# Long convolution, linear layer and routed low-rank product: scaled fp16 halves in place of fp32r halves in the linear layer

**Trace summary.** The page is one execution under the profiler, slowest core; times in us unless marked ns, Lnnn a source line. Parts: engine busy times, 40 slices in busy tenths (PEclk is TensorE's granted clock), DMA queues, the critical chain, the costliest instruction groups (busy, mean ns, idle before and its releaser), DMA issues.

```text
span 373.6 us, 7339 instructions
## 1 busy us (share of the span) xinstructions
PE 337.3 (90%) x2861; PEld 313.1 (84%) x2861; DVE 218.0 (58%) x544; ACT 79.3 (21%) x92; POOL 117.4 (31%) x88
## 2 busy tenths in 40 slices
PE   0033989999999999999999999999999999999996
PEld 0011889898989899998989898999989898989994
DVE  7999995576446634685657536665648543331421
ACT  2925234031222222030312222220302020201000
POOL 3749263234222514052502522160504132221300
PEclk9999999999999999999999999999999999999999
DMA  7908918473818182655629190836446371803011
GB/s 267 404 6 230 378 47 300 148 269 90 312 45 306 59 295 98 198 209 164 232 79 328 32 354 11 281 128 232 162 155 254 97 303 40 298 1 114 2 56 56
DMA packets 31625, 65.78 MB, mean 176 GB/s; under 512 B 6520, under 2 KB 7928, under 8 KB 31608
## 3 DMA queue, kind: packets, MB, share of 16 engines
q1 hardware_dynamic: 31608, 65.55, 50.0%
HBM read 56.07 MB, written 8.68 MB: 173 GB/s over the span
## 4 chain that ended last, share of the span: by engine, by line
PE 85%; DVE 12%; issue 1%; DMA 1%; DVEq 0%
PE lin L543 51%; PE conv L524 25%; PE lin L561 8%; DVE x_lo L745 1%; DVE phase L680 1%; DVE w_lo L752 1%; PE k_sum L503 1%; DVE sm_n L758 1%; DVE whole L678 1%; DVE sm_den L757 1%; DVE x_top L727 1%; DMA rate<-rates 1%; DVE ex_p L608 0%; PE z_turned L554 0%; DVE kern L719 0%
## 5 line engine op out<-in xcount | busy, mean ns | idle before, releaser
L543 PE MATMUL lin<-w_hi,y_hi 128*128 128x364 f32 x384 | 128.5, 335 | 0.0
L543 PE MATMUL lin<-w_lo,y_hi 128*128 128x364 f32 x384 | 126.4, 329 | 0.0
L543 PE MATMUL lin<-w_hi,y_lo 128*128 128x364 f32 x384 | 126.2, 329 | 0.0
L524 PE MATMUL conv<-x_hi,toep 128*128 128x256 f16 (+7 forms) x1024 | 102.0, 227 | 6.7 <-DVE x_lo L745 5.5
L524 PE MATMUL conv<-x_lo,toep 128*128 128x256 f16 (+7 forms) x512 | 95.4, 227 | 0.0
L399 POOL TENSOR_TENSOR y_lo<-y,y_hi 128x1024 fp32r<-128x1024 f32 x16 | 38.7, 2420 | 171.2 <-ACT y_hi L451 171.2
L524 PEld LDWEIGHTS conv<-x_hi,toep 128*128 128x128 f16 x1024 | 79.3, 98 | 12.0 <-DVE x_lo L745 6.4
L543 PEld LDWEIGHTS lin<-w_hi,y_hi 128*128 128x128 f32 x384 | 72.1, 188 | 0.4 <-issue 0.2
L543 PEld LDWEIGHTS lin<-w_lo,y_hi 128*128 128x128 f32 x384 | 72.3, 188 | 0.0
L543 PEld LDWEIGHTS lin<-w_hi,y_lo 128*128 128x128 f32 x384 | 72.2, 188 | 0.0
L608 DVE SCALAR_TENSOR_TENSOR y<-conv,unscale,mask 128x256 f32<-128x256 f32 x64 | 27.9, 479 | 47.9 <-PE conv L524 47.8
(11 more groups left out here) (134 smaller groups left out, 258.1 us busy)
## 6 DMA issues: line engine op xcount, KB each, us to landing
toep<-kernels SPq DMA_DIRECT2D x14, 2048.0 KB, 9.3
xc<-x_cols SPq DMA_DIRECT2D x16, 512.0 KB, 4.2
res<-x_rows SPq DMA_DIRECT2D x16, 512.0 KB, 9.3
out<-res SPq DMA_DIRECT2D x15, 512.0 KB, 2.8
toep<-kernels SPq DMA_DIRECT2D x8, 512.0 KB, 9.3
toep<-weights SPq DMA_DIRECT2D x2, 1092.0 KB, 7.1
w_late<-weights SPq DMA_DIRECT2D x2, 1092.0 KB, 10.7
swapped<-wave SPq DMA_DIRECT2D x12, 64.0 KB, 2.4
```

What stands on the lines that cost most here:

```text
L524: mm = pe.matmul(conv[h // 2][:, h % 2, d:BLOCKS], toep[:, u, part, h, d * P:(d + 1) * P], x[:, u, h, 0:n], start=(d == 0 and part == 0 an ...
L543: mm = pe.matmul(lin[c][:, 0:CH], first[:, u, k], second[:, k, c * CH:(c + 1) * CH], start=(k == 0 and first is y_hi and second is w_hi), ...
```

**Timings so far.**

- time, median of three (lowest, highest): 375.13 us (375.0, 375.65)
- span of the profiled execution: 373.6 us
- TensorE busy: 337.3 us (90%)
- VectorE busy: 218.0 us (58%)
- GpSimd busy: 117.4 us (31%)
- ScalarE busy: 79.3 us (21%)
- chain that ended last: linear matmuls / convolution / low-rank product: 51% / 25% / 8%

**Task.**

```python
# conditioning: causal convolution along the length, masked
K = 2.0 * einsum('hn,hnl->hl', Cs, exp(dtA[:, :, None] * arange(L))).real
y = irfft(rfft(K, 2 * L) * rfft(x * mask, 2 * L))[..., :L] + x * mask * D
y = y * mask
# linear layer and the low-rank product of the best gate
out = y @ W.T + b
scores = y @ gate_w.T + gate_b               # 4 ranks: 8, 16, 32, 64
final = y @ A[:r].T @ B[:, :r].T             # r of the largest score, weight 1
return x + out + final
```

**Change tried.** The weights are scaled by a power of two, found from the sum of their squares, and split into two fp16 halves: ScalarE squares all blocks and later writes `w_hi`, VectorE writes all of `w_lo`. `y` is scaled by a power of two for each group of kernels (`k_reach`, `scale_y`) and split into fp16 halves, `y_lo` now by VectorE; the scale is taken out again in `pick_rank` and in `finish`. The bias moves from GpSimd's addition into two rows of the low-rank product, whose second matmul now has 128 rows. The raw weights have a buffer of their own. In the order of the start, x of tile 0 comes ahead, and TensorE sums the squares ahead of its warm-up matmuls.

```diff
-        w_hi = sb("w_hi", [P, BLOCKS, COLS], F32R)
-        w_lo = sb("w_lo", [P, BLOCKS, COLS], F32R)
+        w_raw = sb("w_raw", [P, BLOCKS, COLS])
+        w_hi = sb("w_hi", [P, BLOCKS, COLS], F16)
+        w_lo = sb("w_lo", [P, BLOCKS, COLS], F16)
...
-        y_hi = sb("y_hi", [P, 2, BLOCKS, P], F32R)
-        y_lo = sb("y_lo", [P, 2, BLOCKS, P], F32R)
+        y_hi = sb("y_hi", [P, 2, BLOCKS, P], F16)
+        y_lo = sb("y_lo", [P, 2, BLOCKS, P], F16)
...
             for t in range(2):
-                sp.wait_ge(w_lo_set, 2 * t + 2)
                 for h in range(HT):
...
+            def square_w(k):
+
+                act.wait_ge(w_in[k // 2], 16)
+                act.activation(w_lo[:, k].bitcast(BF16), w_raw[:, k], ACT.Square, accum_out=w_squares[:, k:k + 1])\
+                    .then_inc(w_squares_set, 1)
+
             def split_w(k):
-                act.wait_ge(w_in[k // 2], 16)
-                act.activation(w_hi[:, k] if k < BLOCKS else b_hi[:], w_raw[k], ACT.Copy).then_inc(w_hi_set, 1)
+                if k == 0:
+                    act.wait_ge(w_scale_set, 1)
+                act.activation(w_hi[:, k], w_raw[:, k], ACT.Copy, scale=w_scale[:]).then_inc(w_hi_set, 1)
...
                 act.activation(z_parts[:], z_turned[:, 0:P], ACT.Copy).then_inc(z_hi_set, 1)
+                act.activation(z_high[0:HALF], z_turned[0:HALF, 0:P], ACT.Copy)
+                act.activation(z_high[HALF:P], bias_rows[HALF:P], ACT.Copy, scale=rescale[HALF:P, u:u + 1])\
+                    .then_inc(z_high_set, 1)
...
                 for c in (2, 0, 1):
                     w = Z0 if c == 2 else CH
-                    for rows, b in ((P, b_hi), (RMAX, b_lo)):
-                        mm = pe.matmul(lin[c][:, 0:w], z_parts[0:rows], b[0:rows, c * CH:c * CH + w],
+                    for z, b in ((z_parts, b_hi), (z_high, b_low)):
+                        mm = pe.matmul(lin[c][:, 0:w], z[:], b[:, c * CH:c * CH + w],
                                        start=False, stop=True, skip_group_check=True)
...
+            pe.wait_ge(w_square_set, 1)
+            pe.wait_ge(x_chain, 4)
+            pe.matmul(w_sum, ones[:], w_square[:], start=True, stop=True).then_inc(w_sum_done, 1)
 
             for _ in range(WARM_UP):
...
-                tt(w_lo[:, k], w_raw[k], w_hi[:, k].bitcast(F32), ALU.subtract).then_inc(w_lo_late_set, 1)
-
+                stt(w_lo[:, k], w_raw[:, k], w_scale[:], w_hi[:, k], ALU.mult, ALU.subtract).then_inc(w_lo_set, 1)
...
+            def split_y(t, u):
+                dve.wait_ge(y_hi_set, t + 1)
+                if later(t, 2):
+                    dve.wait_ge(lin_done[1], t - 1)
+                tt(y_lo[:, u], y[:].rearrange("p i h b -> p i (h b)"), y_hi[:, u], ALU.subtract).then_inc(y_lo_set, 1)
...
                 if isinstance(t, int) and t == 0:
+                    split_y(0, 0)
+                    for k in range(W_EARLY, BLOCKS):
+                        split_w(k)
                     take_kernels(1)
+                    split_b()
...
+                if known(t, TILES) and later(t, 1):
+                    split_y(t, u)
```

More of the change, by code:

```diff
@@ L59 @@
 KROW = P + LENGTH
-LENT = 4
 WARM_UP = 8
-W_POOL = 6
+HALF = RMAX
+LAST = 96
+W_EARLY = 3
 MAGIC = 12582912.0
@@ L115, in build @@
         mask = sb("mask", [P, BLOCKS, BATCH])
-        bias_all = sb("bias_all", [P, LENGTH])
         gate_bias = sb("gate_bias", [P, len(RANKS)])
@@ L140, in build @@
         k_scale = sb("k_scale", [P, TILES])
+        k_reach = sb("k_reach", [P, QUADS], BF16)
+        k_size = sb("k_size", [P, TILES])
+        k_unscale = sb("k_unscale", [P, TILES])
+        y_scale = sb("y_scale", [P, TILES])
+        y_unscale = sb("y_unscale", [P, TILES])
         k_parts = sb("k_parts", [P, QUADS, 2, STEP], F16)
         zeros = sb("zeros", [P, P], F16)
-        w_late = sb("w_late", [P, BLOCKS - LENT, COLS])
-        w_hi = sb("w_hi", [P, BLOCKS, COLS], F32R)
-        w_lo = sb("w_lo", [P, BLOCKS, COLS], F32R)
+        w_raw = sb("w_raw", [P, BLOCKS, COLS])
+        w_hi = sb("w_hi", [P, BLOCKS, COLS], F16)
+        w_lo = sb("w_lo", [P, BLOCKS, COLS], F16)
+        w_squares = sb("w_squares", [P, BLOCKS])
+        w_square = sb("w_square", [P, 1], BF16)
+        w_size = sb("w_size", [P, 1])
+        w_root = sb("w_root", [P, 1])
+        w_rec = sb("w_rec", [P, 1])
+        w_scale = sb("w_scale", [P, 1])
         b_hi = sb("b_hi", [P, LENGTH], F32R)
-        b_lo = sb("b_lo", [P, LENGTH], F32R)
+        b_low = sb("b_low", [P, LENGTH], F32R)
         xc = sb("xc", [P, 2, HT, BLOCKS, BATCH])
@@ L157, in build @@
         unscale = sb("unscale", [P, 2])
+        rescale = sb("rescale", [P, 2])
         toep = sb("toep", [P, 2, 2, HT, LENGTH], F16)
         y = sb("y", [P, BLOCKS, HT, BATCH])
-        y_hi = sb("y_hi", [P, 2, BLOCKS, P], F32R)
-        y_lo = sb("y_lo", [P, 2, BLOCKS, P], F32R)
+        y_hi = sb("y_hi", [P, 2, BLOCKS, P], F16)
+        y_lo = sb("y_lo", [P, 2, BLOCKS, P], F16)
         res = sb("res", [P, 2, LENGTH])
@@ L168, in build @@
         z_parts = sb("z_parts", [P, P], F32R)
+        z_high = sb("z_high", [P, P], F32R)
+        bias_rows = sb("bias_rows", [P, P])
         conv = [ctx.enter_context(nc.psum_tensor(f"conv{n}", [P, 2, BLOCKS, BATCH], F32)) for n in range(2)]
@@ L174, in build @@
         swapped_early = z_turned[:, P:P + HG * STEP].rearrange("p (h a) -> p h a", h=HG)
[L175 to L186, removed]
+        sums = ctx.enter_context(nc.psum_tensor("sums", [P, 8], F32))
+        x_sum, w_sum = sums[:, 0:2], sums[:, 2:3]
+        k_sums = ctx.enter_context(nc.psum_tensor("k_sums", [P, 512], F32))
+        k_sum = k_sums[:, 0:QUADS * P].rearrange("p (q j c) -> p q j c", q=QUADS, j=HT)
+        k_reach_sum = k_sums[:, QUADS * P:QUADS * P + QUADS]
+        b_raw, bias_raw = res[:, 1], res[:, 0]
+        rates_in, coefs_in, skip_in, len_in, b_in, bias_in, gate_in = map(
+            sem, ("rates_in", "coefs_in", "skip_in", "len_in", "b_in", "bias_in", "gate_in"))
+        w_in = [sem(f"w_in{k}") for k in range(0, BLOCKS, 2)]
         xc_in = [sem("xc_in0"), sem("xc_in1")]
@@ L219, in build @@
         w_lo_set = sem("w_lo_set")
-        w_lo_late_set = sem("w_lo_late_set")
+        w_squares_set, w_square_set, w_sum_done, w_scale_set = map(
+            sem, ("w_squares_set", "w_square_set", "w_sum_done", "w_scale_set"))
+        b_hi_set, b_low_set, bias_hi_set, bias_zeroed = map(
+            sem, ("b_hi_set", "b_low_set", "bias_hi_set", "bias_zeroed"))
+        k_reach_set, k_reach_done, y_scale_set = map(sem, ("k_reach_set", "k_reach_done", "y_scale_set"))
+        z_high_set, rows_set = sem("z_high_set"), sem("rows_set")
         x_top_set, x_sum_done, x_scale_set, x_hi_set, x_lo_set = map(
@@ L230, in build @@
         z_hi_set, z_lo_set = sem("z_hi_set"), sem("z_lo_set")
-        bias_set = sem("bias_set")
         res_set = sem("res_set")
@@ L262, in load_res @@
             def load_res(t, u):
-                if isinstance(t, int) and t == 1:
-                    sp.wait_ge(w_lo_set, W_POOL + 1)
+                if isinstance(t, int) and t == 0:
+                    sp.wait_ge(b_low_set, 2)
                 if later(t, 2):
@@ L302, in load_w @@
             def load_w(k):
[L304 to L308, removed]
+                sp.dma_start(w_raw[:, k:k + 2], weights[k:k + 2].rearrange("k p c -> p k c")).then_inc(w_in[k // 2], 16)
             sp.dma_start(rate[:], rates).then_inc(rates_in, 16)
             sp.dma_start(coef[:], coefs).then_inc(coefs_in, 16)
+            load_x(0, 0)
             load_w(0)
-            load_w(2)
             sp.wait_ge(skip_zeroed, 1)
@@ L316, in _ @@
                 sp.dma_start(skip_q[STEP * j:STEP * j + 1, :], skip[j:j + 1, :]).then_inc(skip_in, 16)
+            load_w(2)
             sp.wait_ge(consts_set, 1)
             sp.dma_start(bass.AP(scratch.tensor, 0, [[KROW, 2 * FEATURES], [1, P]]), zeros[:]).then_inc(pad_out, 16)
-            load_x(0, 0)
             load_w(4)
@@ L322, in _ @@
             load_w(6)
-            load_w(BLOCKS)
+            sp.dma_start(b_raw, lora_b).then_inc(b_in, 16)
             sp.dma_start(len_i[:], lengths.partition_broadcast(P)).then_inc(len_in, 16)
             sp.dma_start(gate_bias[:], gate_b.partition_broadcast(P)).then_inc(gate_in, 16)
+            sp.wait_ge(bias_zeroed, 1)
+            for row in (HALF, LAST):
+                sp.dma_start(bias_raw[row:row + 1], bias.partition_broadcast(1)).then_inc(bias_in, 16)
             store_kernels(0)
@@ L334, in _ @@
                     sp.dma_start(toep[:, t, :, h], src).then_inc(early[t][h], 16)
-            sp.dma_start(bias_all[:], bias.partition_broadcast(P)).then_inc(bias_in, 16)
             def step(i, t, u):
@@ L379, in _ @@
             pool.engine_nop().then_inc(consts_set, 1)
+            pool.memset(bias_raw[HALF:P], 0.0).then_inc(bias_zeroed, 1)
+            pool.memset(bias_rows[HALF:P], 0.0).then_inc(pool_chain, 1)
```

(148 more changed lines are left out.)

**Forecast.** From the first linear stage on, TensorE's matmuls were taken to set the time, and VectorE before it. 2.2 us x 16 = 35 us saved, 6 us lost: 375.1 - 35 + 6 = 346 us; predicted 346.5, 341 to 353 eight times in ten.

**Effect.** The edit saved 6.4% of the run time.

The changed kernel takes 351.51 us (351.18 to 352.15); the kernel before, on the same chip, 375.39 us. The ratio is 0.9361, with a 95% interval of [0.9347, 0.9375]. The execution profiled after took 352.15 us and has a span of 350.2 us, 23.4 us less than before.

The account below looks back on a forecast made before the run.

Parts of the forecast that it names:

- The low-rank product: Six low-rank matmuls a tile, 0.318 us each: with 128 rows in both, about 0.15 us apart, saving 1.0 us a tile.
- Fp16 instead of fp32r in the 72 linear matmuls: Linear stages on TensorE: start-to-start time falls from 0.168 to 0.152 us, saving 1.2 us a tile.
- The start: Before the first linear stage VectorE sets the pace; its longer queue moves that stage from 53.9 to about 60 us, 6 us lost.
- The cause of the late start: Ahead of the first linear stage: VectorE's added evictions and splits precede the reduction of the next x, on which TensorE waits.
- VectorE's slack: In each later tile VectorE has time to spare, so y_lo there is off the path.

**Why the prediction was right, and where it was mis-sized.**

The kernel became faster because every tile of TensorE's own work became 2.02 us shorter, 32.3 us in all, and it kept 23.9 us of that (375.39 to 351.51 us), because a longer queue on VectorE ahead of the first linear stage took about 8.6 us back: 6.16 us by the later start of that stage, 2.48 us by a lower clock behind the wait. The forecast of 346.5 us had a shorter low-rank product, shorter linear matmuls and a later start; it was 5 us too low.

- **The low-rank product** was to save 1.0 us a tile, because matmuls of 128 and of 64 rows in turn leave gaps. It saved 0.97 us: six matmuls went from 1.91 to 0.94 us. Another 0.09 us, which the chain of waits counts with the convolution, went with it. With 128 rows in both and nothing else changed, the kernel took 359.80 us instead of 375.25 us, so this part is a little over half of what a tile gained. The Trainium skill, in "TensorEngine Tiling (Array Packing)" under "Key Properties", says that changing the tiling mode drains TensorE. The trace agrees: 1.91 / 6 = 0.318 us a matmul with two shapes in turn, 0.93 / 6 = 0.155 us with one.
- **Fp16 instead of fp32r in the 72 linear matmuls** was to bring the pitch from 0.168 to 0.152 us, scaled from the convolution's fp16 matmuls of 256 columns. This term was mis-sized: it measured 0.1546 us, so a tile saved 0.96 us there instead of 1.2. The step that failed is a reading: 0.31 us were taken as three matmuls of 256 columns, 0.103 us each. The kernel multiplies `x_hi`, `x_lo` and `x_hi` at each width, so the three that started in that time, from one `x_lo` to the next, were two of 256 columns and one of 224, 736 columns in all; scaled to 364 columns, 0.31 us give 0.153 us. The two of 256 columns started 0.11 us apart (44.40 and 44.51 us), which gives 0.156 us; the measured pitch lies between the two. All parts of the tile together gave 2.02 us instead of 2.2, in 16 tiles 32.3 us instead of 35. With the four types changed alone the pitch was the same 0.1546 us, but the kernel only came to 362.45 us: in some tiles a VectorE operation ran beside GpSimd's addition of the bias and ended only with it, and TensorE then waited for VectorE, once with a low clock after it.
- **The start** was to cost 6 us, because VectorE has to split the weights ahead of the reduction on which TensorE waits. The move of the first linear stage came out as sized: 60.09 us instead of 53.93, 6.2 us. That it did so almost to the tenth is in part luck, as the items were not added up: the first convolution was to start 3 us sooner and started 4.7 us sooner (33.07 us instead of 37.77), while VectorE began to evict it only 2.5 us sooner (44.09 instead of 46.63). What the forecast left out is TensorE's clock. After 7.16 us of idle time the granted clock was 0.50 at the start of that stage, and 48 matmuls took 9.90 us instead of 7.42. With 28 matmuls put into the wait, the 48 took 7.42 us from the same start and the kernel 349.56 us. The Trainium skill, in "TensorE: Matmul & The Clock Gate" under "What's actually happening", says that the throttled state is the default and activity releases it. The trace agrees: 0.50 after the idle stretch, 1.00 when it was filled.
- **The cause of the late start** was taken to be VectorE's queue. With five of the eight weight blocks' low halves written by ScalarE as a scaled copy, which leaves out the subtraction of the high halves, the stage started at 53.47 us and the kernel took 343.14 us. Moving the reduction ahead within the queue did not do it: the stage started at 52.76 us, but TensorE then waited 3.72 us for VectorE's choice of the rank, the granted clock was 0.50 behind that wait, and the time was 351.50 us (349.6 to 353.68).
- **VectorE's slack** after the start was forecast, and it held: the convolutions of the changed kernel follow one another at 18.53 us without a wait. With `y_lo` moved to VectorE and the bias left out in the kernel before, and nothing else changed, the time was 375.47 us against 375.25. So the shorter VectorE operations did not bring the gain by themselves.

Two terms account for the miss: 35 - 32.3 = 2.7 us of gain that the tiles did not give, and 2.5 us by the clock.

**What to carry to other kernels.**

When TensorE sets the time of the steady part, look first for matmuls whose start-to-start time is far above what their columns need; here one line with 64 instead of 128 rows cost 15.45 us of 375. Work that is moved to another engine is paid where that engine's queue stands ahead of something TensorE needs, and moving one item forward in a queue may do no more than shift the wait, as it did here: count the whole queue up to the next few things needed. And a wait of TensorE costs more than its length when the next matmuls run at half the clock: 2.48 us more for one of 7.16 us here. When a pitch is read from a timeline, check which matmuls lie between the two starts.

**What the runs showed that was not expected.**

With 128 rows in both low-rank matmuls alone, the chain of waits has the convolution at 6.12 instead of 6.21 us, though no line of it had changed. Counted from start to start, it is the low-rank product that got shorter: from its first matmul to the first of the convolution it took 2.00 us before (128.34 to 130.34) and 0.94 us then (124.64 to 125.58), and from there to the first linear matmul 6.16 and 6.14 us. So the 0.09 us are mostly the gap behind the last matmul of 64 rows. The fp32r pitch follows the columns: in that same kernel, fp32r matmuls of 364 columns started 0.17 us apart and those of 296 columns 0.13 to 0.14 us apart, so a weight load of one fixed length, 188 ns there in every case, is not what spaces them. And in the kernel before with only the types changed to fp16, one convolution ran at a mean granted clock of 0.78 after a wait of TensorE of only 0.55 us; what made the clock fall there was not tried.
